# When GpSimd multiplies tanh values with output weights in the last stage of a four-layer kernel

### Which function is being tuned?

```python
qkv = in_proj_weight[None] * x[:, None, :, :, :, None] + in_proj_bias[None]
q = qkv[:, 0].reshape(n, -1, a)
k = qkv[:, 1].reshape(n, -1, a)
v = qkv[:, 2].reshape(n, -1, a)
q = jax.nn.softplus(q)
k = jax.nn.softplus(k)
s = jnp.cumsum(k[:, :, :, None] * v[:, :, None, :], axis=1)
z = jnp.cumsum(k, axis=1)
numer = jnp.einsum('nsi,nsij->nsj', q, s)
denom = jnp.einsum('nsi,nsi->ns', q, z)[:, :, None]
y = numer / denom
y = jnp.concatenate([jnp.ones_like(y[:, :1]), y[:, :-1]], axis=1)
y = jnp.sum(hid_proj_weight[None] * y[:, None], axis=-1) + hid_proj_bias[None]
y = jnp.sum(out_proj_weight[None] * jnp.tanh(y), axis=1) + out_proj_bias[None]
```

### What was edited?

The gating products of a batch move out of the end of GpSimd's loop body into the next pass of it, between the bias of the query and the subtractions of the lost parts. The first batch has none there, the last pass without preparation runs those of the batch before, and those of the last batch come behind the loop.

```diff
+            def gates(b):
+                for a in range(A):
+                    pool.wait_ge(tanh_ready, b * A + (a + 1))
+                    tt(gated[:, a], gated[:, a], outw[:, a], ALU.mult).then_inc(gated_ready, 1)
+
             def inputs(b, u):
                 add_bias(key, 1, k_scaled, b, biased)
                 pool.wait_ge(v_scaled, b + 1)
                 pool.sem_inc(bias_begun, 1)
                 pool.dma_start(value[:], d["inb_value"][:], accum_op=ALU.add).then_inc(v_ready, 16)
                 add_bias(query[u], 0, q_scaled, b, biased)
+                if not (known(b) and b == 1):
+                    gates(b - 2)
                 take_lost(key, b, 0)
                 take_lost(query[u], b, 1)
 
             def main(b, u, left):
                 if left:
                     inputs(b + 1, 1 - u)
-                for a in range(A):
-                    pool.wait_ge(tanh_ready, b * A + (a + 1))
-                    tt(gated[:, a], gated[:, a], outw[:, a], ALU.mult).then_inc(gated_ready, 1)
+                else:
+                    gates(b - 1)
...
             over_batches(pool, main)
+            gates(B - 1)
```

### Where does the old version spend its time?

The page is one execution under the profiler, slowest core; times in us unless marked ns, Lnnn a source line. Parts: engine busy times, 40 slices in busy tenths (PEclk is TensorE's granted clock), DMA queues, the critical chain, the costliest instruction groups (busy, mean ns, idle before and its releaser), DMA issues. The chain is left out here.

```text
span 2717.9 us, 39733 instructions
## 1 busy us (share of the span) xinstructions
PE 2056.9 (76%) x15188; PEld 1053.6 (39%) x15188; DVE 2073.0 (76%) x2023; ACT 956.8 (35%) x1238; POOL 1397.5 (51%) x1094
## 2 busy tenths in 40 slices
PE   3656646777877877777778766458888998899988
PEld 2445432222322222222222215415555555555555
DVE  5222224888888888888888887789999999999995
ACT  2111116223333333223332106355544555445540
POOL 3000002777777777777777760624445444455442
PEclk9787877899899899989999887969999999999999
DMA  9999973555555555545555523232222222222221
GB/s 363 411 429 430 429 330 94 153 155 157 154 156 154 155 151 141 145 136 152 150 156 154 154 90 133 63 89 55 60 76 77 73 62 62 73 79 71 62 59 59
DMA packets 273069, 418.05 MB, mean 154 GB/s; under 512 B 148292, under 2 KB 223044, under 8 KB 256880
## 3 DMA queue, kind: packets, MB, share of 16 engines
q1 hardware_dynamic: 225072, 281.66, 29.8%
q0 software_dynamic: 47936, 135.56, 18.6%
HBM read 348.70 MB, written 68.33 MB: 153 GB/s over the span
## 5 line engine op out<-in xcount | busy, mean ns | idle before, releaser
L447 POOL DMA_INDIRECT gath<-table,idx x896 | 894.6, 998 | 333.9 <-issue 271.5
L779 PE MATMUL p_y<-share,zt 128*64 128x512 f32 x1024 | 315.9, 703 | 232.9 <-DVE share L660 232.2
L677 DVE TENSOR_TENSOR gath<-gath,p_stat 128x1792 f32<-128x1792 f32 x128 | 258.1, 2016 | 115.0 <-DMA gath<-table,idx 114.9
L1417 PE MATMUL p_state<-xt,tri_early 128*128 128x512 f32 x512 | 235.3, 602 | 28.7 <-DVE prod L1300 28.7
L1183 POOL TENSOR_TENSOR gated<-gated,outw_early 128x512 f32<-128x512 f32 x64 | 136.9, 2140 | 209.5 <-ACT gated L1245 209.5
L291 PE MATMUL acc<-ring,win_a 128*32 128x128 f32 x3072 | 134.2, 341 | 145.3 <-DMA ring<-in_w 120.4
L1300 DVE TENSOR_TENSOR prod<-p_state,query 128x2048 f32<-128x2048 f32 x80 | 182.1, 2276 | 59.7 <-PE p_state L1427 59.7
L779 PEld LDWEIGHTS p_y<-share,zt 128*64 128x64 f32 x1024 | 55.5, 145 | 442.0 <-DVE share L660 388.0
L505 ACT ACTIVATE zt<-p_z 128x384 f32<-128x384 f32 x192 | 92.4, 490 | 270.1 <-PE p_z L717 269.7
L770 PE MATMUL p_conv<-gated_rows,row_of 64*128 64x512 f32 x512 | 155.5, 686 | 42.2 <-ACT parts L497 42.2
L240 DVE COPY win_a<-xh 64x1632 f32 (+1 forms) x32 | 32.3, 1009 | 198.3 <-PE acc L296 197.8
(11 more groups left out here) (264 smaller groups left out, 3849.8 us busy)
## 6 DMA issues: line engine op xcount, KB each, us to landing
ring<-in_w SPq DMA_DIRECT2D x64, 2304.0 KB, 19.4
hidw<-in_hidw SPq DMA_DIRECT2D x34, 1024.0 KB, 5.0
table<-zt SPq DMA_DIRECT2D x256, 112.0 KB
table<-zt SPq DMA_DIRECT2D x512, 56.0 KB
value<-in_inb_value POOLq DMA_DIRECT2D x16, 1024.0 KB, 7.9
gath<-table,idx POOLq DMA_INDIRECT x896, 2.7
xt<-in_x SPq DMA_DIRECT2D x4, 1024.0 KB, 7.8
resid<-xt SPq DMA_DIRECT2D x32, 128.0 KB, 2.3
```

What stands on the lines that cost most here:

```text
L447: nc.gpsimd.indirect_dma_start(out=gath[:, t % SLOTS, k].rearrange("p n c -> p (n c)"), out_offset=None, in_=tables[u], in_offset=bass.Ind ...
L677: tt(g, g, w, ALU.mult).then_inc(weighted, 1)
L779: last = nc.tensor.matmul(p_y[h * C:(h + 1) * C], zt[u][:, j // 2, FETCHED + a, j % 2], share[n % GS][:, h], start=(n == 0), stop=False)
L1417: nc.tensor.matmul(p_state[:, i], tri[:], term(j, i), start=True, stop=False)
```

### How fast was the old version?

| | before |
|---|---|
| time, median of 3 runs | 2714.36 us (2713.24 to 2714.73) |
| the profiled execution's own time | 2719.71 us |
| its span | 2717.9 us |
| VectorE busy | 2073.0 us (76%) |
| TensorE busy | 2056.9 us (76%) |
| GpSimd busy | 1397.5 us (51%) |
| ScalarE busy | 956.8 us (35%) |
| gating products (L1183), 64 of them | 136.9 us, 2140 ns each |

### Faster or slower?

New time over old: 1.0128, so slower.

The changed kernel takes 2749.32 us (median of 4 runs, 2746.40 to 2753.47) against 2714.55 us for the kernel before (4 runs): a ratio of 1.0128, 95% interval 1.0115 to 1.0141, or 34.8 us more. The profiled execution took 2748.02 us, with a span of 2746.2 us.

What follows compares the result with a forecast made beforehand. VectorE was taken to set the pace in the last stage, over 90% busy. 3.4 us idle less 1.05 us won is about 2.35 us in 14 batches, 33 us: 2747 us predicted, range 2734 to 2760.

Steps and rivals of the forecast that it cites:

- Taking the gating away from the tail gives VectorE back about 1.05 us: Tail of each last-stage batch: last two hidden products took 5.54 us beside gating, against 4.49 us for the first two.
- The two engines shut each other out while both read two SBUF tiles: Tail: GpSimd and VectorE seem to block each other; one gating product took 2.79 us against 1.27 us alone.
- VectorE's operation shuts GpSimd out, and the four products end near 2232.5, 7.2 us after they could begin: Between query bias and key subtraction: 5.1 us of products plus VectorE's 2.28 us operation, in a 3.72 us gap.
- VectorE stands idle about 3.4 us at the key: At the key: GpSimd's subtraction ends near 2237 instead of 2233.55, so VectorE idles about 3.4 us.
- No later wait absorbs it; the other idle spans follow TensorE, which follows VectorE: Rest of the batch, after the key: the delay of about 3.4 us is not made up at any later wait.
- 2.35 us in each of 14 batches, 33 us in all: Last stage: 3.4 us idle at the key less 1.05 us won at the tail, in each batch.
- The way to a faster kernel that the prediction named: In the gap: products undisturbed in 4.55 us, delay 0.6 us against 1.05 us won, about 2708 us; chance of faster 0.05.

### Why was the prediction right in the main and what it missed?

The main cause of the 34.8 us is that GpSimd's four gating products now stand ahead of its subtraction of the lost part from the key, for which VectorE waits. VectorE waits there 3.04 us in each of 14 batches, 42.5 us in all, where before it found the key ready. A gain and a second loss stand beside it. With the gating left out a batch took 55.31 us, with all four products in the new place and TensorE's clock held up by 16 thrown-away transposes in a batch 58.40 us, and in the changed kernel as it is 59.09 us; before, 56.38 us. So the place costs 58.40 - 55.31 = 3.09 us, the end of the contention at the tail wins 56.38 - 55.31 = 1.07 us, and TensorE's clock takes another 59.09 - 58.40 = 0.69 us: 2.71 us in a batch.

- *Taking the gating away from the tail gives VectorE back about 1.05 us.* It gave 1.07. The last hidden product had been held up by a gating product that had begun before it; with the gating left out the last two hidden products took 4.47 us instead of 5.54.
- *The two engines shut each other out while both read two SBUF tiles.* The runs bear this out. With only two gating products left, which take 2.49 us and fit into the old gap of 3.72 us, VectorE's operation on the lost part still took 3.33 us instead of 2.28, and VectorE waited 0.88 us for the key. The Trainium skill, page "SBUF — State Buffer", section "Who interferes with whom", states that a VectorE instruction with two SBUF inputs contends with a GpSimd instruction that reads SBUF, and that issue order decides which of the two blocks. The trace agrees: with two products left, the second of them, begun first, ended 1.19 us after VectorE's operation had begun, and this operation took 1.05 us longer.
- *VectorE's operation shuts GpSimd out, and the four products end near 2232.5, 7.2 us after they could begin.* They took 7.01 to 7.05 us. The prediction named one half of it; the other is that VectorE was itself shut out first, for 1.05 us, by a gating product begun before its operation. That half cost nothing, because VectorE's next operation waits for TensorE (1.05 us instead of 2.10).
- *VectorE stands idle about 3.4 us at the key.* It was 3.04 us, or 3.09 us by the batch lengths. This term was some 10% too large.
- *No later wait absorbs it; the other idle spans follow TensorE, which follows VectorE.* Nothing absorbed it, but the step stopped there, and that is where it missed. The delay lengthens TensorE's own idle span ahead of the last of its five sums of VectorE's products in a batch from 1.4 to 2.7 us, and behind this span the granted clock fell in 10 of 15 batches (before, in the first batch alone); sums of 1.97 us then took up to 3.59 us. With the span filled with thrown-away transposes every sum took 1.97 us and the batch was shorter by 0.69 us. With two of the products left out, the same transposes brought the kernel from 1.0048 to 0.9987 of the time before. This term of 0.69 us a batch was not in the sum.
- *2.35 us in each of 14 batches, 33 us in all.* The batch grew by 2.71 us, and the kernel by 34.8 us. That the forecast of 2747 us is so close to 2749.3 us is in part luck, as two errors of opposite sign met: an idle time 0.3 us a batch too long, and a clock term of 0.69 us a batch left out.

The way to a faster kernel that the prediction named needed the four products to run undisturbed in 4.55 us. They took up to 7.05 us, so it did not come about.

### What carries over to other kernels?

An engine that is half idle is not idle everywhere: before moving work into one of its gaps, read who waits for the instruction behind the gap, and how long after it is ready it is taken up. Here the gap was 3.7 us, the slack behind it 0.2 us, and the work 5 us alone and 7 us in company. Read also what the other engine runs in the gap, since two-input work on GpSimd and VectorE hardly overlapped here (twice 2.49 us of products and VectorE's operation of 2.28 us, 7.26 us one after the other, against the 7.05 us), and price the second-hand effect: here a delay on VectorE became an idle span on TensorE, and the longer idle span cost clock.

### What did the runs show of the hardware that had not been expected?

TensorE's granted clock fell behind idle spans of 2.25 to 2.73 us although the engine was at work before and after. The level it fell from is 1.00, which is 2.4 GHz. In one stretch of 6 us the mean is 0.50, which is 1.2 GHz (two products left, from 1843.66 us, a sum of 3.68 us); in the others it fell for part of the stretch, with means of 0.72 to 0.77 in the changed kernel. The first batch has a span of 2.65 us in every kernel without the extra transposes, also before the change, and in all four of them the sum behind it was long (3.31 to 3.68 us). After spans of 2.65 to 2.73 us (changed kernel) the clock fell in 10 of 15 cases, and after spans of 2.25 to 2.65 us (two products left) in 11 of 15, by the length of the sums behind them; after spans of 1.29 to 1.46 us (gating left out, 14 cases) and of 0.75 us or less (the two kernels with extra transposes in the span, 15 cases each) never. Extra work on TensorE, 256 thrown-away transposes, therefore made the kernel with two products left faster (1.0048 to 0.9987 of the time before). Why the clock fell in some batches and not in others with the same span was not tried.
